# Expert blocks of 128 slots, three in each window, in place of one block of 512

### What does this kernel compute?

```python
x = L0_attn_x                       # (4, 1024, 128) f32
xn = layernorm(x)
# attention: 16 heads of 8, softmax over 1024 keys, projection, residual, layer norm
# experts: 8 of them, two of which take each token
probs = softmax(xt @ gate_w + gate_b); _, idx = top_k(probs, 2)
mask = (one_hot(idx, 8).sum(axis=1) > 0)
h1 = relu(einsum('th,ehf->etf', xt, w1) + b1[:, None, :])     # h 128, f 512
out_e = einsum('etf,efh->eth', h1, w2) + b2[:, None, :]
ffn = einsum('eth,te->th', out_e, mask)
return x + attn(xn) + ffn(xn)
```

### What does the change do?

A block has 128 slots, and there are 72 of them in place of 23, three in each of 24 windows (5 to 28). A block takes two tiles: all four pieces of the hidden layer, 128 columns each, side by side in one bank and read by four Relu; and its results, with the next block's turned slots in the same bank, read by one copy. The tiles stand in steps 0, 1, 2, 4, 5 and 6; one turned block stands ahead in window 4. Slot rows are loaded three blocks at a time into four buffers, weights block by block into three. GpSimd places a block's results and gathers the weights for the same place in the next window at three points of each window.

```diff
--- before.py
+++ after.py
...
-BLOCK = 512
-SLOT_BLOCKS = 2 * B * S // BLOCK + E - 1
+BLOCK = P
+IN_WINDOW = 3
+FFN_WINDOWS = -(-(2 * B * S // BLOCK + E - 1) // IN_WINDOW)
+SLOT_BLOCKS = FFN_WINDOWS * IN_WINDOW
 SLOTS = SLOT_BLOCKS * BLOCK
-BT = BLOCK // P
...
-        FFN_LAST = FFN_FIRST + SLOT_BLOCKS - 1
-        FFN_STEPS = tuple(range(7))
+        FFN_LAST = FFN_FIRST + FFN_WINDOWS - 1
+        FFN_STEPS, TURN_STEPS = (0, 1, 2, 4, 5, 6), (7,)
         FFN_TILES = len(FFN_STEPS)
-        TURN_IN, HIDDEN, RESULT = 0, 1, 1 + FT
-        RT = BT // 2
-        assert RESULT + 2 == FFN_TILES
+        assert FFN_TILES == 2 * IN_WINDOW
...
-            shared = sb(two, "shared", [P, SLOTS // P * (D + 1)])
-            fill = shared[:].rearrange("p (n c) -> p n c", c=D + 1)
-            SHARES = (2 * U * CH, 2 * BT * (D + 1), 2 * WC, BLOCK, FT * BLOCK, 2 * BT * D)
-            assert sum(SHARES) <= SLOTS // P * (D + 1)
+            SHARES = (2 * U * CH, 4 * IN_WINDOW * (D + 1), IN_WINDOW * WC, FT * BLOCK, 2 * IN_WINDOW * 2 * BLOCK)
+            shared = sb(two, "shared", [P, max(sum(SHARES), SLOTS // P * (D + 1))])
+            fill = shared[:, 0:SLOTS // P * (D + 1)].rearrange("p (n c) -> p n c", c=D + 1)
             def share(n):
                 return shared[:, sum(SHARES[:n]):sum(SHARES[:n + 1])]
             probs = share(0).rearrange("p (i u s) -> p i u s", i=2, u=U)
-            XR = share(1).rearrange("p (i t c) -> p i t c", i=2, c=D + 1)
-            WB = share(2).rearrange("p (i c) -> p i c", i=2)
-            XT = share(3)
-            HID = share(4).rearrange("p (t s) -> p t s", t=FT)
-            YR = share(5).rearrange("p (i t d) -> p i t d", i=2, d=D)
+            XR = share(1).rearrange("p (i t c) -> p i t c", i=4, c=D + 1)
+            WB = share(2).rearrange("p (i c) -> p i c", i=IN_WINDOW)
+            HID = share(3).rearrange("p (t s) -> p t s", t=FT)
+            YX = share(4).rearrange("p (i c) -> p i c", i=2 * IN_WINDOW)
...
+            def place(i, k, back=0):
+                return ((i % 2) * IN_WINDOW + k - back) % (2 * IN_WINDOW)
...
-                    def load_block(j):
-                        if not 0 <= j < SLOT_BLOCKS:
+                    def load_blocks(i):
+                        if not 0 <= i < FFN_WINDOWS:
                             return
-                        if j == 0:
+                        if i == 0:
                             sp.wait_ge(rows_placed, 2 * SCATTERS)
                         else:
-                            sp.wait_ge(block_rows_in, j * 16)
-                        if j >= 2:
-                            sp.wait_ge(y_placed, (j - 1) * (BT * 16))
-                        sp.dma_start(XR[:, j % 2], slot_rows[j * BLOCK:(j + 1) * BLOCK].rearrange(
-                            "(t p) c -> p t c", p=P)).then_inc(block_rows_in, 16)
+                            sp.wait_ge(block_rows_in, i * 16)
+                        if i >= 4:
+                            sp.wait_ge(y_placed, (i - 3) * (IN_WINDOW * 16))
+                        rows = slice(i * IN_WINDOW * BLOCK, (i + 1) * IN_WINDOW * BLOCK)
+                        sp.dma_start(XR[:, i % 4], slot_rows[rows].rearrange("(t p) c -> p t c", p=P)).then_inc(block_rows_in, 16)
...
-                    def expert(w, k, par):
-                        n = ffn_tile(k)
+                    def turn_slots(to, i, k):
+                        return nc.tensor.transpose(to[:, BLOCK:2 * BLOCK], XR[:, i % 4, k, 0:D], ident[:])
+                    def first_turn(w):
+                        n = ffn_tile(0, TURN_STEPS)
                         pe.wait_ge(tile_out, first_tile(w) + (n + 1 - len(NARROW) + CREDIT_EXP))
-                        if k in (HIDDEN, RESULT):
-                            pe.wait_ge(tile_out, first_tile(w) + (ffn_tile(k - 1) + 1 + CREDIT_EXP))
+                        pe.wait_ge(block_rows_in, 16)
+                        turn_slots(tile_bank(n), 0, 0).then_inc(tile_ready, 1)
+                    def hidden(w, k, i):
+                        n = ffn_tile(2 * k, FFN_STEPS)
+                        pe.wait_ge(tile_out, first_tile(w) + (n + 1 - len(NARROW) + CREDIT_EXP))
+                        if k:
+                            pe.wait_ge(tile_out, first_tile(w) + (ffn_tile(2 * k - 1, FFN_STEPS) + 1 + CREDIT_EXP))
+                        pe.wait_ge(block_weights_in, block_of(w, k) * 16 + 16)
+                        for m in range(FT):
+                            last = mm(tile_bank(n)[:, m * BLOCK:(m + 1) * BLOCK], WB[:, k, m * P:(m + 1) * P],
+                                      YX[:, place(i, k, 1), BLOCK:2 * BLOCK], start=True, stop=True)
+                        last.then_inc(tile_ready, 1)
+                    def results(w, k, i, ahead):
+                        n = ffn_tile(2 * k + 1, FFN_STEPS)
+                        pe.wait_ge(tile_out, first_tile(w) + (n + 1 - len(NARROW) + CREDIT_EXP))
+                        pe.wait_ge(tile_out, first_tile(w) + (ffn_tile(2 * k, FFN_STEPS) + 1 + CREDIT_EXP))
                         to = tile_bank(n)
-                        if k == TURN_IN:
-                            pe.wait_ge(block_rows_in, (w - FFN_FIRST) * 16 + 16)
-                            for t in range(BT):
-                                last = nc.tensor.transpose(to[:, t * P:(t + 1) * P], XR[:, par, t, 0:D], ident[:])
-                        elif k < RESULT:
-                            if k == HIDDEN:
-                                pe.wait_ge(block_weights_in, (w - FFN_FIRST) * 16 + 16)
-                            m = k - HIDDEN
-                            last = mm(to, WB[:, par, m * P:(m + 1) * P], XT, start=True, stop=True)
-                        else:
-                            for i in range(RT):
-                                t = (k - RESULT) * RT + i
-                                for m in range(FT):
-                                    last = mm(to[:, i * D:(i + 1) * D], HID[:, m, t * P:(t + 1) * P],
-                                              WB[:, par, F + m * D:F + (m + 1) * D], start=m == 0, stop=m == FT - 1)
+                        for m in range(FT):
+                            last = mm(to[:, 0:D], HID[:, m, :], WB[:, k, F + m * D:F + (m + 1) * D], start=m == 0, stop=m == FT - 1)
+                        if ahead:
+                            if k == IN_WINDOW - 1:
+                                pe.wait_ge(block_rows_in, (w - FFN_FIRST) * 16 + 32)
+                                last = turn_slots(to, i + 1, 0)
+                            else:
+                                last = turn_slots(to, i, k + 1)
                         last.then_inc(tile_ready, 1)
...
-                            if has_ffn and t in FFN_STEPS:
-                                expert(w, FFN_STEPS.index(t), ffn)
+                            if t in steps:
+                                n = steps.index(t)
+                                if i is None:
+                                    first_turn(w)
+                                elif n % 2 == 0:
+                                    hidden(w, n // 2, i)
+                                else:
+                                    results(w, n // 2, i, ahead or n // 2 < IN_WINDOW - 1)
...
-                    def expert(w, k, par):
-                        n = ffn_tile(k)
+                    def take_turn(w):
+                        n = ffn_tile(0, TURN_STEPS)
                         act.wait_ge(tile_ready, first_tile(w) + (n + 1))
-                        if k == TURN_IN:
-                            nc.scalar.copy(XT, tile_bank(n)).then_inc(tile_out, 1)
-                        elif k < RESULT:
-                            m = k - HIDDEN
-                            nc.scalar.activation(HID[:, m, :], tile_bank(n), ACT.Relu,
-                                                 bias=WB[:, par, B1_AT + m:B1_AT + m + 1]).then_inc(tile_out, 1)
-                        else:
-                            if k == RESULT and (not isinstance(w, int) or w >= FFN_FIRST + 2):
-                                act.wait_ge(y_placed, (w - FFN_FIRST - 1) * (BT * 16))
-                            t = (k - RESULT) * RT
-                            nc.scalar.copy(YR[:, par, t:t + RT, :].rearrange("p t d -> p (t d)"),
-                                           tile_bank(n)[:, 0:RT * D]).then_inc(tile_out, 1)
-                    def exponentials(w, ffn=None, wide=False, turn=True, project_of=None, root_of=None):
-                        has_ffn = ffn is not None
+                        nc.scalar.copy(YX[:, place(0, 0, 1), BLOCK:2 * BLOCK], tile_bank(n)[:, BLOCK:2 * BLOCK]).then_inc(tile_out, 1)
+                    def take_hidden(w, k):
+                        n = ffn_tile(2 * k, FFN_STEPS)
+                        act.wait_ge(tile_ready, first_tile(w) + (n + 1))
+                        for m in range(FT):
+                            last = nc.scalar.activation(HID[:, m, :], tile_bank(n)[:, m * BLOCK:(m + 1) * BLOCK], ACT.Relu,
```

(135 more changed lines are left out.)

### What does the profiler show before the change?

One profiled execution on the slowest core, in us unless ns is written; L12 is line 12 of the kernel. 1 busy time (PEld: TensorE's weight loads), 2 busy tenths in 40 slices (PEclk: granted clock), 3 DMA queues, 4 the chain that ended last, 5 costly groups with the idle time before them and its releaser, 6 DMA issues.

```text
span 1015.9 us, 17412 instructions
## 1 busy us (share of the span) xinstructions
PE 877.2 (86%) x5409; PEld 292.3 (29%) x5409; DVE 745.8 (73%) x864; ACT 688.8 (68%) x1300; POOL 403.1 (40%) x517
## 2 busy tenths in 40 slices
PE   1665979929999999999999989899999999899871
PEld 1551311101233333333333323333333333231111
DVE  7978789929877787777777777777777697789006
ACT  2231258828887877777787867878787777878770
POOL 4444666717232615263333415172333344171210
PEclk9765579969999999899999989999999999999885
DMA  8123064531212131212121211212121311000673
GB/s 315 69 72 94 17 182 133 136 64 50 78 48 69 60 113 51 82 51 77 56 72 52 91 45 51 82 50 83 51 82 51 114 56 54 5 29 8 85 118 103
DMA packets 65876, 78.70 MB, mean 77 GB/s; under 512 B 12174, under 2 KB 49678, under 8 KB 65662
## 3 DMA queue, kind: packets, MB, share of 16 engines
q1 hardware_dynamic: 46458, 47.67, 16.1%
q0 software_dynamic: 16528, 28.08, 10.9%
q10 hardware_dynamic: 2804, 1.85, 0.7%
HBM read 47.61 MB, written 33.65 MB: 80 GB/s over the span
## 4 chain that ended last, share of the span: by engine, by line
PE 56%; issue 12%; DVE 10%; SPq 7%; POOL 6%; DMA 4%; ACT 4%; ACTq 0%; POOLq 0%; DVEq 0%
PE bank L667 17%; PE bank L713 17%; PE bank L738 8%; PE bank L733 7%; SPq L482 2%; ACT shared L1032 2%; DVE row_max L1287 2%; PE bank L702 2%; SPq L492 2%; POOL slot_rows L1494 2%; DMA work<-attn_sums 1%; DMA attn_sums<-sums 1%; POOL y_rows L1517 1%; PE bank L728 1%; PE bank L618 1%
## 5 line engine op out<-in xcount | busy, mean ns | idle before, releaser
L1287 DVE TENSOR_REDUCE row_max<-bank 128x1 f32<-128x1024 f32 x512 | 615.6, 1220 | 195.9 <-PE bank L667 189.2
L1032 ACT ACTIVATE shared<-bank 128x512 f32<-128x512 f32 x1024 | 546.2, 600 | 112.2 <-PE bank L702 106.2
L702 PE MATMUL bank<-QS,KS 51*128 51x512 bf16 x1024 | 322.9, 393 | 34.7 <-DMA QS<-max_parts 21.4
L667 PE MATMUL bank<-KS,QS 48*128 48x512 bf16 x1024 | 311.8, 398 | 27.4 <-DVE row_max L1287 18.5
L713 PE MATMUL bank<-shared,VS 128*32 128x512 f32 x2048 | 281.5, 622 | 0.7 <-ACT shared L1032 0.7
L1477 POOL COPY VS<-V 128x32 f32<-128x32 f32 x128 | 24.5, 209 | 412.5 <-PE bank L713 412.5
L667 PEld LDWEIGHTS bank<-KS,QS 48*128 48x128 bf16 x1024 | 60.1, 95 | 363.3 <-issue 202.4
L733 PE MATMUL bank<-shared 128*128 128x512 f32 x184 | 102.5, 639 | 0.0
L1517 POOL DMA_INDIRECT y_rows<-shared x92 | 90.2, 980 | 27.4 <-issue 21.0
L702 PEld LDWEIGHTS bank<-QS,KS 51*128 51x128 bf16 x1024 | 66.2, 94 | 98.4 <-ACT shared L1032 71.0
L738 PE MATMUL bank<-shared 128*128 128x128 f32 x736 | 94.4, 281 | 0.0
(11 more groups left out here) (209 smaller groups left out, 556.7 us busy)
## 6 DMA issues: line engine op xcount, KB each, us to landing
slot_rows<-shared SPq DMA_DIRECT2D x1, 5934.0 KB, 17.1
shared<-slot_rows SPq DMA_DIRECT2D x23, 258.0 KB, 5.0
attn_sums<-sums SPq DMA_DIRECT2D x128, 32.0 KB
X<-y_rows POOLq DMA_DIRECT2D x2, 2048.0 KB, 20.0
q_parts_rows<-parts SPq DMA_DIRECT2D x24, 128.0 KB
QS<-max_parts SPq DMA_DIRECT2D x192, 2.0 KB
work<-attn_sums SPq DMA_DIRECT2D x6, 512.0 KB, 6.3
KS<-k_parts_rows SPq DMA_DIRECT2D x31, 96.0 KB
```

The lines of the kernel that those rows point to most:

```text
L667: last = mm(bank[:, 2 * (i % 2) + c, :], QS[rows, q:q + P], KS[rows, k:k + CH], start=True, stop=True)
L702: mm(logits_bank(t, u, wide, ffn), KS[rows, k:k + P], QS[rows, q:q + CH], start=True, stop=True).then_inc(tile_ready, 1)
L1032: nc.scalar.activation(probs[:, t % 2, u, :], logits_bank(t, u, wide, has_ffn), ACT.Exp).then_inc(tile_out, 1)
L1287: v_.tensor_reduce(row_max[:, half, n:n + 1], two_banks(2 * (i % 2)), AX_X, ALU.max).then_inc(item_read, 1)
```

### What were the times without the change?

| what | value |
|---|---|
| time, median of 3 (lowest to highest) | 1018.98 us (1018.79 to 1019.16) |
| the profiled execution: its time, its span | 1018.24 us, 1015.9 us |
| TensorE (PE) busy | 877.2 us, 86% |
| VectorE (DVE) busy | 745.8 us, 73% |
| ScalarE (ACT) busy | 688.8 us, 68% |
| GpSimd (POOL) busy | 403.1 us, 40% |
| from 300 to 500 us: PE, DVE, ACT busy | 193.35, 151.13, 157.58 of 200 us |
| Relu of a hidden tile, 128x512 (L1016) | 92 of 685 ns |
| DMA traffic | 78.70 MB |

### What was predicted before the run?

The prediction took TensorE to set the pace in windows with expert work. It summed -45 us of work, +21 us given back and +4 us for late weights to -20 us: 999 us, between 983 and 1015 us.

### Did it help?

Change in run time: +1.6%.

The changed kernel takes 1032.55 us (median; 1029.62 to 1037.07) beside 1019.07 us (1018.79 to 1019.54) for the kernel before. These medians differ by 13.5 us. The ratio on record is 1.0162, 95% interval 1.012 to 1.0204, or 16 us of 1019; it is one of averages, and comes out when the thirteen runs of the kernel before that stand beside the first two experiments are averaged with these four. The execution that was profiled is the slowest of the four (1037.07 us, span 1035.2 us), so its trace shows some 4 us more than the median.

A forecast was written before the change was run, and what follows sets the result against it.

The forecast's parts named there:

- Work saved on TensorE: In the windows with expert work, less padding cuts TensorE's work from 202 us to 157 us, about 45 us.
- 21 us given back to ScalarE in hidden steps: 72 hidden steps end on ScalarE at about 3.5 us; some 0.3 us in each is given back, 21 us.
- The gathers of weights: Where GpSimd divides for a finished batch first, the next block's weights come late; 4 us added.
- The strongest rival: GpSimd makes each window's first hidden tile wait some 2 us for weights or bank, 48 us; about 1043 us; slower 0.12.

The follow-up runs named there:

- the first two experiments: Changed kernel with slot rows loaded one window earlier (ratio 0.9881); changed kernel with weight gathers cut from 1156 to 128 columns from the fourth block on (1.0018).

### Why was the prediction wrong?

The main cause of the slower time is that the slot rows arrive late. These are the copied tokens of the expert blocks, which SyncE loads and TensorE turns (transposes) before it works on them. The change turns the first block of a window in step 6 of the eight steps (0 to 7) of the window before, two steps earlier than the old kernel, and leaves the load of those rows where it was in SyncE's order. TensorE waited 27.2 us for them, in 16 places of the profiled execution, and nine of these waits, all those of 1.6 us and more, were followed by a stretch at the lower clock. With nothing but this load moved one window earlier, the ratio to the kernel before went from 1.0162 to 0.9881: the late rows cost 28.6 us of 1019, by the two intervals within some 6 us. A ratio of 0.9881 is about 1007 us, inside the predicted range of 983 to 1015 us. The fourth buffer that the move needs was already in the changed kernel.

- **Late rows: not in the prediction at all; this is the step that failed.** It took its sum from TensorE, ScalarE and the weights, and put the wait for slot rows at nothing without a reason. The old profile shows no wait for them, but that hid a thin margin: in most odd windows of the old kernel the rows were wanted about 6.6 us after their issue, and loads landed after 5.0 us (median). Moving the use forward by two steps of some 3 us spent more than the margin: in the changed kernel the rows are wanted 1.0 to 1.9 us after their issue in the odd windows from 9 on, and land after 2.6 to 3.4 us. The issue itself is late: in window 21, for one, SyncE waited 11.6 us for GpSimd's maxima, with the row load queued behind them. The Trainium skill, page "DMA: Bandwidth & Descriptors", section "Anatomy of one DMA — SWDGE (gpsimd) path", says that a transfer's wait on a semaphore is done by the sequencer that issues it, before dispatch. The trace agrees: the row load was issued 6.8 us after that wait had ended, behind the maxima and the sums.
- **Work saved on TensorE: right in kind, too large in size.** The prediction put it at 45 us, from 8.8 to 6.5 us in a window. With the rows early, a window away from the ends of batches went from 26.33 to 25.05 us, and TensorE's busy time in it from 26.22 to 24.55 us. A step with results fell from 4.06 us to 3.27 to 3.88 us, a step with a hidden tile stayed (3.12 and 3.16 us), and a step without expert work lasts 2.4 to 2.6 us, with four exponentials on ScalarE (2.06 us) and two maxima of 1.22 us each on VectorE still in it; there are two such steps now where there was one. A transpose, put at 0.13 us, took 0.27 us. Over 23 windows 1.28 us each is 29 us; window 28, which had no expert work, grew by 3.2 us (20.60 to 23.81 us). That leaves 26 us.
- **21 us given back to ScalarE in hidden steps: wrong.** Four Relu of 128 columns took 1.14 us, within the forecast 0.7 to 1.5 us, but ScalarE still waits for TensorE (0.21 us before the group of four), and the hidden step ended at 3.16 us, not 3.5 us: 0.04 us more than before, 3 us in 72 steps. The two errors nearly cancel, by luck: 45 less 21 is 24. With late rows and full gathers both taken away the kernel ran at 0.9742, 26 us of 1019 faster, but these 26 us also hold a start that is 5 us earlier (below), so they do not confirm the 26 us counted by windows.
- **The gathers of weights: 4 us forecast, 14 us measured.** With the rows early, gathers cut from 1156 to 128 columns took the ratio from 0.9881 to 0.9742. The mechanism that was named is there: where GpSimd finishes a batch first, the weights come late, with 5.8 us of waits in three windows. Left out was that with full gathers the keys and queries of the next batch come late too (8.6 us of waits in two places, 3.0 us with small gathers), and that the clock fell at three of these five waits. Within the windows with expert work all of the difference lay in the twelve at the ends of batches, 348.8 and 331.1 us.
- **The strongest rival: the right kind of loss, the wrong transfer.** It had TensorE wait some 2 us in each window for weights or a bank behind GpSimd, and 1043 us. TensorE did wait 0.7 to 3.2 us in 16 places, but for the rows behind SyncE; for weights it waited 0.5 us in the changed kernel.

So the sum that the runs give is -26 us for the work and the earlier start, +14 us for the traffic of the gathers and +28 us for the late rows, +16 us in all, where the prediction had -20 us. How the 28 us divide between waiting and clock is known in part: in window 21 it is 1.64 us of waiting and 1.66 us beyond it, and in the six odd windows away from the ends of batches 12.5 us of waits went with 21.1 us of longer windows. No run kept the waits and took the lower clock away.

The first window's sums came 5 us earlier after the change (159.6 us in place of 164.6 us from the start), in all four kernels with small blocks. The table of slots is smaller there (4644 KB in place of 5934 KB to fill), but no run took this apart.

### What carries over to other kernels?

When a change moves the use of a buffer earlier, find its load in the order of the queue that issues it, and compare the time from issue to use with the time to landing, before and after; a profile without a wait says nothing about the margin. An engine that fills its windows can pay for a wait of under 2 us twice, once in idle time and once at the lower clock. A load whose address is known long ahead can be issued a window earlier, in front of transfers that wait for another engine. More loads of the same size are paid for where other large loads stand (here at the ends of batches), or where they delay a load that has no margin, and not evenly over the kernel.

### What did the runs show of the hardware?

In the changed kernel nine waits of TensorE for the slot rows, of 1.6 to 3.2 us, were followed by the lower clock, and seven of 0.7 to 1.3 us were not. After the wait of 1.64 us in window 21 the trace grants half speed from 737.8 to 741.2 us. The Trainium skill, page "TensorE: Matmul & The Clock Gate", section Terms, puts the cost of throttled time at that time multiplied by the share of pulses withheld. As an estimate by it, half of 3.4 us is 1.7 us; the 1.66 us that window 21 lost beyond the wait agrees. After the wait of 1.33 us in window 13 the clock stayed full, and that window lasted 26.60 us against 25.05 us without a wait. The length of the wait alone does not decide it: with small gathers and late rows the clock fell after a wait of 1.77 us (window 5) and stayed full after one of 1.73 us (window 7), and with full gathers and the rows early it stayed full after two waits of 1.92 us for weights.

Gathers of 592 KB each (128 rows of 1156 float32), three to a window, cost nothing in the windows away from the ends of batches once the slot rows came early: 25.05 us with them (72 GB/s in window 21) and 25.05 us with the small ones (25 GB/s).
